# One load for both projection weights, products of two pairs computed directly, and another set of statistics for the last batch

## The edit

1. wq and wk come as one tensor with one load for a chunk on one queue (SyncE's); before, each had four loads, on SyncE's and ScalarE's queue. The first chunk comes in two halves, and the first matmuls are of 256 columns on the first half. W is stored by column half and loaded between the inputs of pairs 0 and 1.
2. 8 idle matmuls in place of 13 ahead of the first product.
3. Y of pairs 2 and 3 is computed with eight block products, without adds but for one difference; three high and three low parts for each half follow. Pair 0's unfused V products move ahead of the first Y, and pair 1's go to bank y_c of their own.
4. Low parts are shared out otherwise: VectorE takes those of the first two W blocks and GpSimd those of the other two; GpSimd has no low parts of Y for pairs 2 and 3.
5. For the last batch VectorE computes mean and variance with bn_stats and bn_aggr, and ScalarE computes 1/sqrt of both batches of the last pair by Ln and Exp; before, ScalarE's squares and GpSimd's pow. SyncE stores batch 0 of that pair and ScalarE issues the store of batch 1.

```diff
-WARM_UP = 13
+WARM_UP = 8
...
+FIRST_Y = 4
...
-            for o in range(chunks):
-                sp.dma_start(wqt_raw[:, o, :], wqt[:, o, :]).then_inc(wqk_loaded[o], 16)
...
-            for k in range(2):
-                load_raw(0, k)
             for h in range(2):
-                load_w(h)
+                sp.dma_start(wqk_raw[:, 0, h, :, :], wqk[:, 0, h, :, :]).then_inc(first_loaded[h], 16)
+            for o in range(1, chunks):
+                sp.dma_start(wqk_raw[:, o, :, :, :], wqk[:, o, :, :, :]).then_inc(wqk_loaded[o - 1], 16)
...
+            load_raw(0, 0)
+            load_w(1)
+            load_raw(0, 1)
+            load_w(0)
...
+            def second_y(j, k):
+                cols = slice(j * P, (j + 1) * P)
+                one, other = second_banks[j]
+                left = m_hi[:, k, :, cols], m_lo[:, k, :, cols]
...
+                if k in (A11, S3):
+                    to = one if k == A11 else other
+                    product(to[:, 0:HALF], left, (xo_hi[1][:, A11, :, :], xo_lo[1][:, A11, :, :]), True)
+                    last = product(to[:, HALF:BANK], left, second_a21, False)
                 else:
...
+                    blocks = slice(A12, A22 + 1)
+                    to = one if k == A12 else other
+                    last = product(to.rearrange("p (a b) -> p a b", a=2), left,
+                                   (each_chunk(xo_hi[1], blocks), each_chunk(xo_lo[1], blocks)), False)
...
                 attend(0, 0)
-                early_y(1, A11)
-                plain_product(1, False, 0, 0).then_inc(v_done, 1)
-                early_y(1, S2)
...
+                for k in (A11, S3, A12, S4):
+                    second_y(1, k)
...
+                    else:
+                        pe.wait_ge(second_y_lo, 4)
...
-            for o in range(chunks - 1):
+            pe.wait_ge(first_wk_hi, 1)
+            pe.wait_ge(first_hi, 1)
+            for i in range(2):
+                m_quarter(wq_hi, wk_hi, i, 0, first=True)
...
+            before_first_y()
             for j in range(2):
                 first_step(j)
             opening()
...
             for o in range(chunks):
-                act.dma_start(wkt_raw[:, o, :], wkt[:, o, :]).then_inc(wqk_loaded[o], 16)
...
+            def last_root(b, variance, scale):
+                one = slice(b, b + 1)
+                nc.scalar.activation(last_log[:, one], variance, ACT.Ln, bias=eps[:, :], scale=scale).then_inc(last_log_done, 1)
+                act.wait_ge(last_log_done, b + 1)
+                nc.scalar.activation(rstd[1][:, one], last_log[:, one], ACT.Exp, scale=-0.5).then_inc(last_rstd, 1)
...
+            nc.vector.bn_stats(last_stats[:, :], x_in[3][:, 1, :]).then_inc(stats_done, 1)
+            dve.wait_ge(stats_done, 1)
+            nc.vector.bn_aggr(last_moments[:, :], last_stats[:, :]).then_inc(moments_done, 1)
...
-            y_lo_first_slot(0, 2)
             x_lo_part(0, 4, S1, S4, 2)
-            s1_s3(0, 5)
-            s2_s4(0, 5)
-            y_lo_second_slot(0, 2)
...
-            for b in range(2):
-                pool.wait_ge(last_var, b + 1)
-                nc.gpsimd.tensor_tensor(rstd[1][:, b:b + 1], var_eps[1][:, b:b + 1], minus_half[:, b:b + 1], ALU.pow
-                                        ).then_inc(last_rstd, 1)
```

More of the change, by code:

```diff
@@ L101, in graph_attention_layernorm @@
         raw = [sb(f"raw{s}", [P, 8, HALF]) for s in range(2)]
-        yt = [sb(f"yt{j}", [P, 4, HALF]) for j in range(2)]
+        v_lo0 = sb("v_lo0", [P, 2 * d], F32R)
+        with ExitStack() as early:
+            second_a21 = [t[:, :, :] for t in (sb("a21_hi_t", [P, 2, HALF], F32R, early),
+                                               sb("a21_lo_t", [P, 2, HALF], F32R, early))]
+        yt1 = sb("yt1", [P, 4, HALF])
         zeros = sb("zeros", [P, BANK], BF16)
@@ L205, in both_slots @@
             return each_pair(t)[:, ::3, :] if len(t.shape) == 2 else each_pair(t)[:, :, ::3, :]
-        wqk_loaded = [sem(f"wqk_loaded{o}") for o in range(chunks)]
-        w_loaded = [sem(f"w_loaded{h}") for h in range(2)]
+        first_loaded = [sem(f"first_loaded{h}") for h in range(2)]
+        wqk_loaded = [sem(f"wqk_loaded{o}") for o in range(1, chunks)]
+        w_loaded = [sem(f"w_loaded{g}") for g in range(2)]
         raw_loaded = [sem(f"raw_loaded{s}") for s in range(2)]
@@ L226, in graph_attention_layernorm @@
         mt_done = sem("mt_done")
+        a21_hi, a21_lo = [sem(f"a21_hi{s}") for s in range(2)], [sem(f"a21_lo{s}") for s in range(2)]
+        second_y_done, second_copied, second_diff, second_y_hi, second_y_lo = (
+            sem("second_y_done"), sem("second_copied"), sem("second_diff"), sem("second_y_hi"), sem("second_y_lo"))
         plain_w_hi, plain_w1_lo, plain_w2_lo = sem("plain_w_hi"), sem("plain_w1_lo"), sem("plain_w2_lo")
@@ L320, in seven, with seven_y, y_group @@
             return there(r, k) and 4 * r + k >= FIRST
+        def seven_y(r, k):
+            return there(r, k) and 4 * r + k >= FIRST_Y
+        def y_group(r, k):
+            return 2 * r + k // 2 - FIRST_Y // 2
         block = ctx.enter_context(nc.Block())
@@ L482, in plain_product @@
                 else:
-                    cols, to = slice(P, P + HALF), v_b[:, b * HALF:(b + 1) * HALF]
+                    cols, to = slice(P, P + HALF), unfused_bank[q][:, b * HALF:(b + 1) * HALF]
                 return product(to, left, (wy_hi[:, place, :, cols], wy_lo[:, place, :, cols]), f == 0)
[L486 to L514, removed]
-                else:
[L516 to L522, removed]
@@ L524, in opening @@
-            def opening():
-                pe.wait_ge(m_split, 4)
-                pe.wait_ge(mt_done, 4)
+            def second_y(j, k):
+                cols = slice(j * P, (j + 1) * P)
+                one, other = second_banks[j]
+                left = m_hi[:, k, :, cols], m_lo[:, k, :, cols]
+                if k == A11 and j == 0:
+                    for pp in range(2):
+                        pe.wait_ge(x_lo_a[pp], 1)
+                        pe.wait_ge(a21_lo[pp], 1)
+                    pe.wait_ge(first_y_lo, 2)
+                elif k == A12 and j == 0:
+                    for pp in range(2):
+                        pe.wait_ge(x_lo_a[pp], 2)
+                elif k == S3 and j == 1:
+                    pe.wait_ge(plain_v_lo, 4)
+                if k in (A11, S3):
+                    to = one if k == A11 else other
+                    product(to[:, 0:HALF], left, (xo_hi[1][:, A11, :, :], xo_lo[1][:, A11, :, :]), True)
+                    last = product(to[:, HALF:BANK], left, second_a21, False)
+                else:
+                    blocks = slice(A12, A22 + 1)
+                    to = one if k == A12 else other
+                    last = product(to.rearrange("p (a b) -> p a b", a=2), left,
+                                   (each_chunk(xo_hi[1], blocks), each_chunk(xo_lo[1], blocks)), False)
+                last.then_inc(second_y_done, 1)
@@ L595, in half @@
                     else:
-                        pe.wait_ge(plain_v_lo, 6)
                         pe.wait_ge(w_lo_done, 3)
+                        for pp in range(2):
+                            pe.wait_ge(x_lo_s[pp], 1)
+                        pe.wait_ge(second_y_lo, 5)
+                        pe.wait_ge(second_diff, 2)
                     v_product(S2, slot, s, v_b, opens=True)
@@ L640, in half @@
                     pe.wait_ge(v_c22, m + 1)
+                    if m == 0:
+                        for pp in range(2):
+                            pe.wait_ge(x_lo_s[pp], 2)
                     v_product(S4, slot, s, v_c)
@@ L752, in _, with m_product @@
                 nc.tensor.matmul(bank[2], zeros[:, 0:P], zeros[:, :], start=True, stop=True)
-            def m_product(a, b, o, i, first=False, last=False):
-                return nc.tensor.matmul(m_bank[i], a[:, o, i * P:(i + 1) * P], b[:, o, :], start=first, stop=last)
-            for o in range(chunks - 1):
+            def m_product(a, b, o, i, last=False):
+                return nc.tensor.matmul(m_bank[i], a[:, o, i * P:(i + 1) * P], b[:, o, :], start=False, stop=last,
+                                        skip_group_check=True)
@@ new lines, in m_quarter @@
+            def m_quarter(a, b, i, h, first=False):
+                cols = slice(h * HALF, (h + 1) * HALF)
+                nc.tensor.matmul(m_bank[i][:, cols], a[:, 0, i * P:(i + 1) * P], b[:, 0, cols], start=first, stop=False,
+                                 skip_group_check=True)
+            pe.wait_ge(first_wk_hi, 1)
+            pe.wait_ge(first_hi, 1)
+            for i in range(2):
+                m_quarter(wq_hi, wk_hi, i, 0, first=True)
+            pe.wait_ge(first_lo, 1)
+            for i in range(2):
+                m_quarter(wq_lo, wk_hi, i, 0)
@@ new lines, in _ @@
+            pe.wait_ge(first_lo, 2)
+            for i in range(2):
+                m_quarter(wq_hi, wk_lo, i, 0)
+            pe.wait_ge(wk_hi_done, 1)
```

(120 more changed lines are left out.)

394 lines of the change are left out of this document (223 added, 171 removed).

## The program it belongs to

```python
def _L0_gnn_ref(feature, graph, weight, wq, wk):
    output = jnp.einsum('bni,io->bno', feature, weight)
    q = jnp.einsum('bni,io->bno', feature, wq)
    k = jnp.einsum('bni,io->bno', feature, wk)
    alpha = jnp.einsum('bno,bmo->bnm', q, k)
    alpha = jnp.maximum(alpha, 0.0) * (graph != 0).astype(alpha.dtype)
    alpha = jax.nn.softmax(alpha, axis=1)
    return jnp.einsum('bnm,bmo->bno', alpha, output)

# x: 128 x 128 x 512 float32, adj: 128 x 128 x 128 int32, the three weights 512 x 512
x = _layernorm(x + _L0_gnn_ref(x, adj, weight, wq, wk), axis=-1)     # eps 1e-5
```

## Baseline

| what | value |
|---|---|
| time, median of two runs | 150.03 us |
| the profiled execution: its time, its span | 148.69 us, 146.9 us |
| spans of the 8 cores (granted TensorE clock) | 146.9 (0.817), 145.0 (0.818), 136.8 (0.975), 134.7 (0.984), 144.7 (0.885), 146.7 (0.881), 143.6 (0.822), 145.8 (0.819) |
| busy on the slowest core (0) | TensorE 136.9 us (93%), VectorE 109.4 (74%), ScalarE 84.4 (57%), GpSimd 80.7 (55%) |
| core 0, TensorE busy from 25 to 60 us | 35.00 of 35 us |
| core 0, TensorE busy from 60 to 80 us | 18.48 of 20 us |
| core 0, busy from 30 to 40 us | VectorE 9.30, GpSimd 9.84, ScalarE 5.59 of 10 us |
| core 0, granted clock 0 to 10 us / 10 to 15 / 15 to 140 | 1.00 / 0.84 / 0.81 |
| core 3, its longest wait of TensorE within the work | 3.1 us, for VectorE's wy_lo |

### One profiled run, no edit

The page is one execution under the profiler, slowest core; times in us unless marked ns, Lnnn a source line. Parts: engine busy times, 40 slices in busy tenths (PEclk is TensorE's granted clock), DMA queues, the critical chain, the costliest instruction groups (busy, mean ns, idle before and its releaser), DMA issues.

```text
span 146.9 us, 2338 instructions; the slowest of 8 cores (134.7 to 146.9 us)
## 1 busy us (share of the span) xinstructions
PE 136.9 (93%) x763; PEld 125.6 (86%) x763; DVE 109.4 (74%) x240; ACT 84.4 (57%) x209; POOL 80.7 (55%) x94
## 2 busy tenths in 40 slices
PE   6989999999999999997899999999999999999920
PEld 2458868889999999997799999999999999999910
DVE  0359669999898689994884798977727787697771
ACT  2315489538315690639656685595156787777640
POOL 0000009999996599938969564162212556611871
PEclk9998888888888888888888888888888888888875
DMA  4999896000000760063175105310480071063073
GB/s 124 140 345 403 259 310 209 0 0 0 0 0 0 171 195 0 0 161 129 39 270 157 36 4 170 115 29 7 154 245 2 0 241 44 4 165 121 13 272 143
DMA packets 8411, 17.18 MB, mean 117 GB/s; under 512 B 720, under 2 KB 2000, under 8 KB 8400
## 3 DMA queue, kind: packets, MB, share of 16 engines
q1 hardware_dynamic: 7680, 15.73, 34.1%
q10 hardware_dynamic: 720, 1.31, 3.1%
HBM read 12.85 MB, written 4.19 MB: 116 GB/s over the span
## 4 chain that ended last, share of the span: by engine, by line
PE 68%; POOL 11%; DMA 9%; DVE 4%; ACT 2%; issue 2%; POOLq 1%; ACTq 0%; SPq 0%; DVEq 0%
PE banks L426 56%; DMA wkt_raw<-in_wkt 6%; PE banks L755 5%; PE banks L664 5%; DMA raw<-in_xt 3%; POOL wy_lo L1680 2%; POOL xo_lo L1680 2%; POOL wr_lo L1680 2%; POOL raw L1686 1%; POOL raw L1687 1%; PE banks L676 1%; POOL raw L1695 1%; POOL raw L1693 1%; DVE v_lo L1215 1%; DVE yt L1218 1%
## 5 line engine op out<-in xcount | busy, mean ns | idle before, releaser
L426 PE MATMUL banks<-xo_hi,m_hi 128*128 128x256 f32 (+1 forms) x100 | 32.5, 325 | 0.3 <-DVE m_lo L1215 0.3
L426 PE MATMUL banks<-xo_hi,m_lo 128*128 128x256 f32 (+1 forms) x100 | 32.5, 325 | 0.0
L426 PE MATMUL banks<-xo_lo,m_hi 128*128 128x256 f32 (+1 forms) x100 | 32.5, 325 | 0.0
L426 PE MATMUL banks<-wy_hi,xo_hi 128*128 128x384 f32 (+1 forms) x80 | 28.6, 357 | 1.5 <-POOL wy_lo L1680 1.5
L426 PE MATMUL banks<-wy_hi,xo_lo 128*128 128x384 f32 (+1 forms) x80 | 28.4, 355 | 0.0
L426 PE MATMUL banks<-wy_lo,xo_hi 128*128 128x384 f32 (+1 forms) x80 | 28.4, 355 | 0.0
L426 PEld LDWEIGHTS banks<-xo_hi,m_hi 128*128 128x128 f32 x100 | 21.9, 219 | 1.5 <-issue 0.8
L426 PEld LDWEIGHTS banks<-xo_hi,m_lo 128*128 128x128 f32 x100 | 22.0, 220 | 0.7
L426 PEld LDWEIGHTS banks<-xo_lo,m_hi 128*128 128x128 f32 x100 | 21.9, 219 | 0.7
L426 PEld LDWEIGHTS banks<-wy_hi,xo_hi 128*128 128x128 f32 x80 | 17.5, 219 | 2.0 <-issue 1.7
L1680 POOL TENSOR_TENSOR wy_lo<-yt,wy_hi 128x384 fp32r<-128x384 f32 (+2 forms) x9 | 9.5, 1054 | 16.5 <-ACT wy_hi L865 7.3
(11 more groups left out here) (163 smaller groups left out, 322.7 us busy)
## 6 DMA issues: line engine op xcount, KB each, us to landing
x_in<-in_x SPq DMA_DIRECT2D x8, 512.0 KB, 5.0
raw<-in_xt SPq DMA_DIRECT2D x6, 512.0 KB, 4.5
out_y<-x_in SPq DMA_DIRECT2D x6, 512.0 KB, 3.2
wqt_raw<-in_wqt SPq DMA_DIRECT2D x4, 256.0 KB, 7.5
wkt_raw<-in_wkt ACTq DMA_DIRECT2D x4, 256.0 KB, 8.8
w_raw<-in_w SPq DMA_DIRECT2D x2, 512.0 KB, 12.2
adj_in<-in_adjt SPq DMA_DIRECT2D x8, 128.0 KB, 5.1
out_y<-x_in SPq DMA_DIRECT2D x3, 256.0 KB, 2.1
```

The source lines that it names most:

```text
L426: last = nc.tensor.matmul(to, lt[:, c, :], rt[:, c, :], start=opens and c == n == 0, stop=c == 1 and n == 2, skip_group_check=not opens)
```

## A guess before measuring

TensorE was taken to bound the kernel, busy 93% of the slowest core's span. Terms -1.2 - 1.3 + 1.7 - 0.8 - 0.6 = -2.2 us took 150.03 to about 147.8, rounded to 147.6 us, range 143.5 to 150.0.

## Measured

The edit saved 7.2% of the run time.

| | before | after |
|---|---|---|
| median | 149.65 us (10 executions, 147.63 to 152.87) | 139.22 us (11 executions, 137.61 to 147.01) |
| ratio | | 0.9285, 95% interval 0.9209 to 0.9361 |
| the profiled execution: time, span | 148.69 us, 146.9 us | 138.35 us, 136.6 us |

The change is faster by 7.2%. On this first chip six cores of the kernel before fell to 0.81 of the clock in its profiled execution, and all its times here lie clear of the 141.14 to 143.40 us that it took without fallen cores on two other chips, so the ratio in all likelihood compares executions with fallen cores with executions of the changed kernel in which none fell.

What follows compares the result with a forecast made beforehand.

Steps and rivals of the forecast that it cites:

- The clock: TensorE's granted clock: priced on the slowest core; a core with a higher clock waited 3.1 us, not 1.5, and would gain more.
- Start: First product, after wk's load: half a chunk from one queue comes some 1.5 us earlier, of which 1.2 us lasts.
- The long wait: TensorE's wait of 1.5 us for GpSimd's low parts of Y, dropped for pairs 2 and 3: 1.3 us gained.
- The rival that the prediction named: Second Y's high and low parts come in one burst, pair 2's wait stays, about 151.5 us; no separate chance given.
- Small gaps: Gaps in which M is split, filled by unfused V products ahead of the first Y: perhaps 0.6 us gained.
- Added work: TensorE's 84 matmuls of 256 columns become the equivalent of 96, at 0.14 us each: 1.7 us lost.
- Tail: Last residual to last store's issue, 3.5 us: one-pass VectorE statistics and two short ScalarE steps take 0.8 us less.
- The forecast that fewer idle matmuls cost nothing: Ahead of the first product: the five idle matmuls fewer cost nothing by themselves.

## Review

### Why the prediction was wrong

The forecast was 147.6 us, and 139.22 us was measured. The main cause of the measured outcome, stated outright: the kernel's own gain is only 3 to 5 of the 10.4 us, and the rest, 6 to 8 us, comes from the granted clock. On the first chip the profiled execution of the kernel before had six of eight cores at 0.81 of TensorE's clock, four of them from 11 or 12 us nearly to the end, and the changed kernel had fallen cores in only 4 of 12 executions. Two comparisons show the own gain. Without fallen cores the ratio was 0.9664, 0.9714 and (with 13 idle matmuls in the changed kernel too) 0.9701 on three other chips, where it was 0.9285 here; 3.1% of 149.65 us are 4.6 us. With fallen cores the changed kernel took 146.48 to 147.01 us on the first chip, 2.9 us under the 149.65. And a fall is dear: on another chip the kernel before took 142.24 us (median) without and 150.2 us with one, 8 us apart.

**The clock, the step that failed.** The prediction took all prices on the slowest core at 0.81 and said only that "a core with a higher granted clock waited 3.1 us instead of 1.5 and would gain more". It treated the clock as given and put its change at nothing, without a reason. The spans of before already showed that it could differ: cores 2 and 3 had 0.975 and 0.984 with the same work and ended 10 to 12 us before core 0. Two outcomes were measured: 146.48 to 147.01 us in the four executions with fallen cores, to which the forecast was near, and 137.61 to 139.37 us in the other eight. Of an execution of the changed kernel with cores at 0.81 to the end there is no trace, so whether the terms of the sum were right there, or their errors cancelled, stays open.

The Trainium skill, TensorE: Matmul & The Clock Gate, Part 1, tells of a peak-current limiter that sets a die to 13/16 of the clock, and advises to budget 1.95 GHz, not 2.4, for dense matmuls on all cores. The level agrees with this case (13/16 is 0.8125; the rows show 0.81). That it takes a whole die does not: in the kernel before, cores 0 and 1 fell while 2 and 3 of the same die never stood at 0.81, and in the changed kernel's profile none of eight cores fell, with TensorE busy 91% of the span.

**Start, forecast 1.2 us gained.** The mechanism was right, and the size was right or too small. On one chip, without fallen cores, the last product of M (the product of both weights that comes first) began 2.25 us earlier (20.19 to 17.94 us, mean of eight cores; the kernel before had 8 idle matmuls there, which changed its time by less than 0.5%), and the whole lead of the first product (2.2 us) lasted. On a second chip it came 1.3 us earlier (18.86 to 17.59 us) with the new loads and the halved chunk put into the kernel before, there with 13 idle matmuls against 8. One load on one queue also came more evenly: VectorE's first work on the last chunk began within 1.0 to 2.0 us over the cores in six traces with it, and within 2.0 to 6.9 us in five traces with two queues. The time is that of the slowest core, so an evener load counts.

**The long wait, forecast 1.3 us gained.** The prediction took GpSimd's 1.5 us on core 0 and the 3.1 us on a core with a higher clock for the same wait. They are two, some 10 us apart. GpSimd's is gone as forecast, in every trace with the changed second part; before, it was on four of eight cores (0.3 to 1.5 us), and on another chip with 8 idle matmuls and no fallen core on three (0.8 to 1.6 us, the last on the slowest core). The 3.1 us were for VectorE's low parts, ahead of the first seven-product V, and they stayed, at 2.9 us on all eight cores of the changed profile. So the step that failed here is the sentence that a core with a higher clock would gain more: of its 3.1 us it gained 0.2, and 0.4 in the mean on the other chip. The rival that the prediction named, a wait as long as before and 151.5 us, had this wait nearly right and the time wrong, since the gains beside it paid for the added work.

**Small gaps, forecast 0.6 us gained.** From M's last product to the first seven-product V they shrank from 1.45 to 0.04 us (mean of eight cores, the two traces of one chip), so this term was too small. The moved V products, the other Y and the other sharing of low parts were not separated.

**Added work, forecast 1.7 us lost.** TensorE has 3072 columns more, which is 12 matmuls of 256; at full clock two starts of 256 columns are 0.12 us apart (17.14 and 17.26 us, core 5 after), which makes 1.4 us. All of it lies in the stretch from M's last product to the first seven-product V. That stretch became 1.53 us shorter in the mean all the same, and 1.15 us (44.70 to 43.55) on a core whose clock stayed full in it in both traces; the forecast had 0.6 gained and 1.7 lost there. Shorter waits give some 0.7 us of it after the added work (4.97 to 2.88 us on that core, less 1.4); where the remaining 0.4 to 0.5 us come from was not looked for.

**Tail, forecast 0.8 us gained.** The mechanism was right, and 0.6 us were measured (6.25 to 5.63 us from TensorE's end to the last instruction). bn_stats took 0.69 us, the aggregate 0.18, Ln 0.29 and Exp 0.20 us. The Trainium skill, ScalarE: Activation LUTs, section What ACT_TABLE_LOAD costs, gives about 280 ns for an ACTIVATE with a pointer as bias and 186 ns for one with immediate operands; the trace agrees with both (Ln has the pointer).

**The forecast that fewer idle matmuls cost nothing** holds at an equal clock: with 8 in the kernel before, ratio 0.9995. But they may have been no neutral part of the change: with that alone cores fell in 2 of 17 executions against 12 of 24, on two chips, a difference that chance brings in about 2 of 100 cases.

**What stays open** is why the fall is rarer, and by which part on the first chip. With the old loads and 8 idle matmuls the changed kernel had no fall in 4 executions, with 13 idle matmuls and the new loads 2 in 5; these counts are too small to separate the parts, and chips differ: on one of them even the kernel before had no lasting fall in 11 executions. In the kernel before, 13 idle matmuls run straight into the first products on six of eight cores, and after 8 all cores pause, by 0.5 to 3.5 us in two traces; in the changed kernel, whose first products come earlier, half of the cores do not pause after 8. That this pause matters was not tested.

### What to carry to other kernels

Read spans and granted clocks of all cores before costing a change: where some cores stand at 0.81 and others near 1.00 with the same work, forecast both cases. Here the clock was worth more than the change (8 us, against 3 to 5). Compare kernels on the same chip and at the same clock; the same change was worth 7.2% on one chip and 3.4% on another. And before a wait is priced, see on the other cores whether it is one wait: GpSimd's 1.5 us and VectorE's 3.1 us stood at different products, and the change removed only the first.

### What the runs showed of the hardware that was not expected

In every execution with a fall, cores fell to 0.81 in neighbouring pairs (0 and 1, 6 and 7, 4 and 5 in the kernel before's profile), at 10 to 12 us or as late as 69 us. On the first chip they stayed there to the end in that profile (mean clock of a fallen core 0.81 to 0.83 in the changed kernel's four executions with a fall); on the third, in a profile of the changed kernel, they ended after 5 to 16 us while TensorE was still busy, and all eight cores had them (mean clock 0.93 to 0.97). With one load for both weights on one queue, VectorE's first work on the last chunk varied by 1.0 to 2.0 us over the cores, with two queues by 2.0 to 6.9 us.
